# A ring of three output buffers and a pair of input buffers in the last stage of an attention and mixture-of-experts kernel

## The chip, the cores and the metric

The kernel runs on one core of a Trainium2 chip, as one program. The metric is the device time of one execution in microseconds (us). The three timed runs of the kernel before gave 2246.77, 2247.07 and 2249.94 us; the median is 2247.07.

## The reference

A linear-attention block is followed by a feed-forward block with 32 routed experts and one shared expert, over 8192 tokens (T = 4 x 2048) of 512 values. What the changed stage computes is the end of the feed-forward block, cut here to its core:

```python
x = x + layernorm(attention(layernorm(x)))          # this x is stored as "x1"
xn = layernorm(x)
acc = sum over the chosen experts                    # the stages before leave it in "acc"
out = acc + silu(xn @ sw1.T) * (xn @ sw3.T) @ sw2.T  # the shared expert, 512 -> 256 -> 512
return x + layernorm(out)
```

## The kernel before, in words

Six stages run one after the other, each in a block of its own that ends in a barrier of all engines. The last one is `combine_stage` (L1418). It takes the tokens in NG = 16 groups of G = 512. For a group n:

- SyncE (SP) issues three loads of 1 MB: `xT[n]` (the normalised tokens, transposed, as a high and a low float16 part, from `xT2`; L1461), `total[n]` (the experts' sum, from `acc`; L1464), and `x1[n]` (the residual; L1468). SP issues them in this order and waits in this order too, so a wait ahead of one load holds every later load back.
- TensorE runs `up(n)` (L1490 to 1498): 32 matmuls of 512 columns, out of `xT[n]`, into the banks `gates` and `ups`. Then `down(n)` (L1500 to 1509): 16 matmuls into `ys`. Its order is up(0), and then for each n: up(n+1), down(n).
- ScalarE computes the silu (L1526) and the high part of the hidden values (L1532), scales `total` by the norm (L1537) and issues the store of `x1[n]` to `out`, 1 MB, on its own DMA queue (L1543).
- VectorE multiplies gate and up (L1572), makes the low part (L1577), adds `ys` to `total` (L1584), takes the statistics (L1589, L1594), and adds `total` into `x1` (`add(n)`, L1608), which counts `out_ready` up. Its order in the loop is: hidden(n+1, ·), include(n, ·), measure(n, ·), and add(n-1) close to the end of round n.
- GpSimd computes the inverse root of the variances (L1479, L1481).

`xT`, `total` and `x1` each have RING = 4 buffers, and group n uses number n % 4. So SP waits for three things from n = 4 on: `xT[n]` for the end of up(n-4) (`up_ready`, L1460), `total[n]` for add(n-4) (`out_ready`, L1463), and `x1[n]` until the store of group n-4 has landed (`out_stored`, L1467).

Of the kernel before, what the change touches and what calls it, by code (L numbers as in the profile page):

```python
# [5 lines left out]
P = 128  # L6
# [7 lines left out]
G = 512  # L14
NG = T // G
A = G // P
EC = E // P
# [14 lines left out]
F16 = mybir.dt.float16  # L32
# [1176 lines left out]
def expert_stage(nc, io, keep):  # L1209

    with ExitStack() as ctx:
        t = Tools(nc, ctx, "s6")
        IC = I // P
        RING, AHEAD = 6, 3
        w1, w3 = (t.pair(n, [P, EC, I], BF16) for n in ("w1", "w3"))
        w2 = t.pair("w2", [P, IC, E], BF16)
        slot = [t.sb(f"slot{r}", [P, A, 2], U32) for r in range(RING)]
        rows = [t.sb(f"rows{r}", [P, A, 2 * E], F16) for r in range(AHEAD)]
# [10 lines left out]
        gathered = [t.sem(f"gathered{r}") for r in range(AHEAD)]  # L1229
        slot_loaded = [t.sem(f"slot_loaded{r}") for r in range(RING)]  # L1230
        cleared, turned_ready, xT_ready, up_ready, gate_ready, h_ready, high_ready, low_ready = (
# [7 lines left out]
        def _(sp):  # L1239
            def load_slot(e):  # L1240
                if e >= RING:
                    sp.wait_ge(added[(e - RING) % 2], 16 * A * ((e - RING) // 2 + 1))
                sp.dma_start(slot[e % RING][:], filled[e]).then_inc(slot_loaded[e % RING], 16)

# [174 lines left out]
def combine_stage(nc, io, keep):  # L1419
# [5 lines left out]
    with ExitStack() as ctx:  # L1425
        t = Tools(nc, ctx, "s7")
        IC = I // P
        RING = 4
        w1, w3, w2 = t.sb("w1", [P, EC, I], BF16), t.sb("w3", [P, EC, I], BF16), t.sb("w2", [P, IC, E], BF16)
        xT = [t.sb(f"xT{r}", [P, 2, EC, G], F16) for r in range(RING)]  # L1430
        gate, h = t.pair("gate", [P, G]), t.pair("h", [P, G])
        parts = t.pair("parts", [P, IC, 2, G], F16)
        total = [t.sb(f"total{r}", [P, A, E]) for r in range(RING)]
# [4 lines left out]
        ups = [t.psum(f"ups{b}") for b in range(2)]  # L1438
        ys = [t.psum(f"ys{b}") for b in range(2)]
        w_loaded = t.sem("w_loaded")  # L1440
        xT_loaded = [t.sem(f"xT_loaded{r}") for r in range(RING)]
        acc_loaded, x1_loaded, out_stored = (
            [t.sem(f"{n}{r}") for r in range(RING)] for n in ("acc_loaded", "x1_loaded", "out_stored"))
        up_ready, gate_ready, h_ready, high_ready, low_ready, y_ready, y_used, w2_ready = (
            t.sem(n) for n in ("up_ready", "gate_ready", "h_ready", "high_ready", "low_ready", "y_ready", "y_used",
                               "w2_ready"))
# [5 lines left out]
        @block.sync  # L1452
        def _(sp):
            sp.dma_start(w1[:], io["sw1"].rearrange("(c p) i -> p c i", p=P)).then_inc(w_loaded, 16)
            sp.dma_start(w3[:], io["sw3"].rearrange("(c p) i -> p c i", p=P)).then_inc(w_loaded, 16)
            sp.dma_start(w2[:], io["sw2"].rearrange("(c p) i -> p c i", p=P)).then_inc(w_loaded, 16)
            for n in range(NG):
                r = n % RING
                if n >= RING:
                    sp.wait_ge(up_ready, IC * (n - RING + 1))  # L1460
                sp.dma_start(xT[r][:].rearrange("p s c q -> p (s c q)"), io["xT2"][n]).then_inc(xT_loaded[r], 16)  # L1461
                if n >= RING:
                    sp.wait_ge(out_ready, n - RING + 1)  # L1463
                sp.dma_start(total[r][:], io["acc"][n * G:(n + 1) * G, :].rearrange("(a p) e -> p a e", p=P)  # L1464
                             ).then_inc(acc_loaded[r], 16)
                if n >= RING:
                    sp.wait_ge(out_stored[r], 16 * (n // RING))  # L1467
                sp.dma_start(x1[r][:], io["x1"][n * G:(n + 1) * G, :].rearrange("(a p) e -> p a e", p=P)  # L1468
                             ).then_inc(x1_loaded[r], 16)
# [13 lines left out]
        @block.tensor  # L1483
        def _(pe):
            pe.wait_ge(w_loaded, 48)
            pe.wait_ge(w2_ready, 1)

            def up(n):
                pe.wait_ge(xT_loaded[n % RING], 16 * (n // RING) + 16)
                for i in range(IC):  # L1490
                    if n >= 1:
                        pe.wait_ge(h_ready, IC * (n - 1) + i + 1)
                    for bank, w in ((gates[i], w1), (ups[i], w3)):
                        for c in range(EC):
                            for s in range(2):
                                mm = nc.tensor.matmul(bank[:], w[:, c, i * P:(i + 1) * P], xT[n % RING][:, s, c, :],  # L1496
                                                      start=(c == 0 and s == 0), stop=(c == EC - 1 and s == 1))
                    mm.then_inc(up_ready, 1)

            def down(n):  # L1500
                pe.wait_ge(low_ready, IC * (n + 1))
                for a in range(A):
                    if A * n + a >= 2:
                        pe.wait_ge(y_used, A * n + a - 1)
                    for i in range(IC):
                        for s in range(2):
                            mm = nc.tensor.matmul(ys[a % 2][:], parts[n % 2][:, i, s, a * P:(a + 1) * P], w2[:, i, :],  # L1507
                                                  start=(i == 0 and s == 0), stop=(i == IC - 1 and s == 1))
                    mm.then_inc(y_ready, 1)

            up(0)
            for n in range(NG):
                if n + 1 < NG:
                    up(n + 1)
                down(n)
# [142 lines left out]
def build(nc, io):  # L1658
    for name, (shape, dt) in SCRATCH.items():
        io[name] = nc.dram_tensor(f"{name}_dram", shape, dt, kind="Internal").ap()  # L1660
    with ExitStack() as ctx:
        keep = {n: ctx.enter_context(nc.sbuf_tensor(f"keep_{n}", s, d)) for n, (s, d) in CONSTS.items()}
        keep["wo"] = ctx.enter_context(nc.sbuf_tensor("keep_wo", [P, 2, EC, E], F16))
        keep["feat"] = ctx.enter_context(nc.sbuf_tensor("keep_feat", [KR, H, M], F16))
        keep["ahead"] = ctx.enter_context(nc.sbuf_tensor("keep_ahead", [KR, H, G], F16))
        keep["ahead_loaded"] = Tools(nc, ctx, "keep").sem("ahead_loaded")
        with ExitStack() as weights:
            keep["wqkv"] = weights.enter_context(nc.sbuf_tensor("keep_wqkv", [P, 2, EC, 3 * E], F16))
            setup_stage(nc, io, keep)
            project_stage(nc, io, keep)  # L1670
        with ExitStack() as sums:
            for name in ("sumv", "sumk"):
                keep[name] = sums.enter_context(nc.sbuf_tensor(f"keep_{name}", [P, C, H, D], F32))
            sums_stage(nc, io, keep)
            attend_and_route_stage(nc, io, keep)
        expert_stage(nc, io, keep)
        combine_stage(nc, io, keep)
# [63 lines left out]
```

## Time and profile before

| | us |
|---|---|
| median of the timed runs | 2247.07 |
| the profiled execution, its own time | 2246.77 |
| its span | 2244.9 |
| the last stage in it, from the first load's issue to the end | 234.3 |

The span runs from the first to the last instruction of the profiled execution. Each engine has a timeline in us from the span's start. A number in square brackets behind an instruction is how long its engine stood idle before it, and what released it. SPq and ACTq are the sequencers of SyncE and ScalarE: a row of theirs is the issue of a DMA, and the transfer itself ends later. PE is TensorE, DVE is VectorE. The stages ahead of the last one are not touched by the change.

### The profile page before, as it was taken

The page shows a single profiled execution, that of the slowest core. Times are in us where ns is not written, and L with a number is a line of the kernel's source. Part 1 is how long each engine was busy: PE and PEld are TensorE (multiplying, and loading weights), DVE is VectorE, ACT ScalarE, POOL GpSimd, SP SyncE. Part 2 cuts the span into 40 slices and gives each one's busy share as a digit, 9 for nine tenths or more (in the row PEclk, how much of TensorE's full clock was granted, in tenths as well). Part 3 has the DMA queues.
Part 4 walks back from the last instruction along what each step waited for, and adds up shares of the span by engine and source line. Part 5 has one row for each costly group of instructions (what it writes and reads, how often), then busy time and mean ns, then how long its engine had stood idle before and what let it go on. Part 6 is the DMA issues. An engine that isn't in the chain of part 4 may idle for free. (4 is left out here: it accounts for less than half of the span.)

```text
span 2244.9 us, 33633 instructions
## 1 busy us (share of the span) xinstructions
PE 1848.0 (82%) x12931; PEld 890.3 (40%) x12976; DVE 1254.2 (56%) x2226; ACT 1123.7 (50%) x1369; POOL 782.5 (35%) x715
## 2 busy tenths in 40 slices
PE   3999999999979998898788787612999999939885
PEld 3444444444437786133222232311444444414331
DVE  5566666666650000378788888851334444426776
ACT  2555555554525665677676675412444444413342
POOL 0000000000000000025677677875587888730100
PEclk9999999999998999999899998755999999979997
DMA  5352525255328886677876764423589999868895
GB/s 173 112 198 100 198 100 199 99 196 167 124 104 211 206 210 163 165 199 161 230 196 191 217 195 134 150 94 86 118 166 204 213 218 198 191 123 312 305 332 206
DMA packets 215407, 402.00 MB, mean 179 GB/s; under 512 B 29652, under 2 KB 108884, under 8 KB 198624
## 3 DMA queue, kind: packets, MB, share of 16 engines
q1 hardware_dynamic: 110800, 221.36, 34.7%
q10 hardware_dynamic: 67584, 122.17, 15.9%
q0 software_dynamic: 36864, 56.32, 12.9%
q8 instruction: 103, 1.69, 0.3%
q14 instruction: 56, 0.46, 0.1%
HBM read 236.54 MB, written 174.46 MB: 183 GB/s over the span
## 5 line engine op out<-in xcount | busy, mean ns | idle before, releaser
L315 PE MATMUL s_proj<-s_xT,keep_wqkv 128*128 128x512 f16 x1536 | 341.8, 379 | 0.0
L1192 POOL DMA_INDIRECT slot_dram<-s_filled,s_slots x256 | 291.9, 1140 | 83.2 <-issue 79.2
L1278 POOL DMA_INDIRECT acc_dram<-s_y,s_slot x128 | 200.4, 1566 | 77.5 <-DVE s_y L1407 37.9
L834 PE MATMUL s_y<-keep_wo,s_at_hl 128*128 128x512 f16 x768 | 194.4, 407 | 37.0 <-ACT s_z L925 35.8
L315 PEld LDWEIGHTS s_proj<-s_xT,keep_wqkv 128*128 128x128 f16 x1536 | 147.8, 98 | 183.2 <-issue 12.6
L294 PE MATMUL s_proj<-keep_wqkv,s_xT 128*128 128x512 f16 x768 | 179.0, 391 | 32.7 <-ACT s_xT L462 32.7
L358 POOL TENSOR_SCALAR s_rstd<-s_mv 128x4 f32<-128x4 f32 x16 | 16.0, 998 | 519.0 <-DVE s_mv L373 519.0
L406 DVE TENSOR_TENSOR s_by_cos<-s_proj,s_table 128x1024 f32<-128x1024 f32 x64 | 78.4, 1224 | 186.7 <-PE s_proj L315 186.7
L478 ACT ACTIVATE s_hl<-s_rot 128x1024 f16<-128x1024 f32 x64 | 67.6, 1057 | 224.8 <-DVE s_rot L419 224.8
L611 ACT ACTIVATE s_phi<-s_logits 128x1024 f32<-128x1024 f32 x128 | 131.1, 1024 | 85.6 <-PE s_logits L632 85.6
L904 ACT ACTIVATE s_phi<-s_logits 128x1024 f32<-128x1024 f32 x128 | 131.2, 1025 | 78.2 <-PE s_logits L803 77.5
L1357 ACT ACTIVATE s_xT<-s_turned 128x1024 f16<-128x1024 f16 x128 | 123.4, 1019 | 77.8 <-PE s_turned L1304 77.8
L1267 POOL DMA_INDIRECT s_rows<-rows_dram,s_slot x128 | 137.6, 1075 | 51.1 <-issue 35.6
L1393 DVE SCALAR_TENSOR_TENSOR s_h<-s_gate,s_ups 128x512 f32<-128x512 f32 x64 | 44.0, 687 | 184.4 <-ACT s_gate L1369 184.4
L834 PEld LDWEIGHTS s_y<-keep_wo,s_at_hl 128*128 128x128 f16 x768 | 74.1, 103 | 176.9 <-ACT s_z L925 67.7
L1304 PE MATMUL s_turned<-keep_ident,s_rows 128*128 128x128 f16 x1024 | 79.6, 222 | 77.9 <-DMA s_rows<-rows_dram,s_slot 64.3
L672 PE MATMUL s_parts<-s_phi,s_v 128*33 128x128 f32 x2048 | 138.8, 278 | 3.3 <-DMA s_v<-v_dram 2.3
L1319 PE MATMUL s_gates<-s_xT,s_w 128*128 128x512 f16 x512 | 124.4, 387 | 9.9 <-ACT s_xT L1357 9.9
L1332 PE MATMUL s_ys<-s_w,s_parts 128*128 128x512 bf16 x481 | 124.4, 380 | 3.5 <-DVE s_y L1407 1.7
L294 PEld LDWEIGHTS s_proj<-keep_wqkv,s_xT 128*128 128x128 f16 x768 | 75.1, 100 | 129.5 <-ACT s_xT L462 40.3
L1319 PE MATMUL s_ups<-s_xT,s_w 128*128 128x512 f16 x512 | 122.1, 382 | 0.0
L1369 ACT ACTIVATE s_gate<-s_gates 128x512 f32<-128x512 f32 x64 | 38.2, 597 | 167.3 <-PE s_ups L1319 167.3
(156 smaller groups left out, 3339.2 us busy)
## 6 DMA issues: line engine op xcount, KB each, us to landing
s_x<-x_in SPq DMA_DIRECT2D x32, 1024.0 KB, 8.1
qk_dram<-s_hl ACTq DMA_DIRECT2D x32, 1024.0 KB, 5.9
keep_ahead<-qk_dram SPq DMA_DIRECT2D x48, 512.0 KB
s_w<-W_in SPq DMA_DIRECT2D x96, 256.0 KB, 3.7
acc_dram<-s_zero SPq DMA_DIRECT2D x17, 1024.0 KB, 11.5
v_dram<-s_v ACTq DMA_DIRECT2D x16, 1056.0 KB, 5.9
s_v<-v_dram SPq DMA_DIRECT2D x16, 1056.0 KB, 11.0
s_spread<-share_dram SPq DMA_DIRECT2D x64, 256.0 KB
```

The lines of the kernel that those rows point to most:

```text
L294: mm = nc.tensor.matmul(proj[half][:, 512 * b:512 * b + 512], left, right, start=(c == 0 and i == 0), stop=(c == EC - 1 and i == 2))
L315: mm = nc.tensor.matmul(out[:, 512 * b:512 * b + 512], left, right, start=(c == 0 and i == 0), stop=(c == EC - 1 and i == 2))
L611: nc.scalar.activation(phi[n % 2][:].rearrange("p h m -> p (h m)"), logits[n % 2][:], ACT.Exp, scale=1.0 / M_SCALE).then_inc(phi_ready, 1)
L672: mm = nc.tensor.matmul(parts[ch % 2][at:at + D + 1, h // 2 * M:(h // 2 + 1) * M], v[n % 2][:, a * H + h, :], phi[half][:, h % HALF, :], s ...
L834: mm = nc.tensor.matmul(y[m % 2][:], at_hl[n % 2][:, s, c, a * P:(a + 1) * P], keep["wo"][:, w, c, :], start=(c == 0 and i == 0), stop=(c ...
L904: nc.scalar.activation(phi[m % PHIS][:].rearrange("p h q -> p (h q)"), logits[:], ACT.Exp, scale=1.0 / M_SCALE).then_inc(phi_ready, 1)
L1192: nc.gpsimd.indirect_dma_start(out=io["slot"], out_offset=bass.IndirectOffsetOnAxis(ap=slots[n % 2][:, a * K + j:a * K + j + 1], axis=0), ...
L1267: nc.gpsimd.indirect_dma_start(out=rows[r][:, a, :], out_offset=None, in_=io["rows"], in_offset=bass.IndirectOffsetOnAxis(ap=slot[e % RING ...
L1278: nc.gpsimd.indirect_dma_start(out=io["acc"], out_offset=bass.IndirectOffsetOnAxis(ap=slot[e % RING][:, a, 0:1], axis=0), in_=y[e % 2][:, ...
L1319: mm = nc.tensor.matmul(bank[:], w[:, c, i * P:(i + 1) * P], xT[k][:, s, c, :], start=(c == 0 and s == 0), stop=(c == EC - 1 and s == 1))
L1332: mm = nc.tensor.matmul(ys[a % 2][:], parts[k][:, i, s, a * P:(a + 1) * P], w2[k][:, i, :], start=(i == 0 and s == 0), stop=(i == IC - 1 a ...
L1357: nc.scalar.activation(xT[k][:, :, :, a * P:(a + 1) * P], turned[a % 2][:].bitcast(F16).rearrange("p (s c q) -> p s c q", s=2, c=EC), ACT. ...
```

## The change

RING goes from 4 to 3, so `total` and `x1` have three buffers each and their waits look three groups back instead of four. `xT` no longer follows RING: it becomes a pair, group n uses number n % 2, and its load waits for the end of up(n-2). On every engine the instructions and their order stay the same; what changes is what the loads of SP wait for, and which buffer they use.

```diff
-        RING = 4
+        RING = 3
-        xT = [t.sb(f"xT{r}", [P, 2, EC, G], F16) for r in range(RING)]
+        xT = t.pair("xT", [P, 2, EC, G], F16)
-        xT_loaded = [t.sem(f"xT_loaded{r}") for r in range(RING)]
+        xT_loaded = [t.sem(f"xT_loaded{k}") for k in range(2)]
             for n in range(NG):
                 r = n % RING
-                if n >= RING:
-                    sp.wait_ge(up_ready, IC * (n - RING + 1))
-                sp.dma_start(xT[r][:].rearrange("p s c q -> p (s c q)"), io["xT2"][n]).then_inc(xT_loaded[r], 16)
+                if n >= 2:
+                    sp.wait_ge(up_ready, IC * (n - 1))
+                sp.dma_start(xT[n % 2][:].rearrange("p s c q -> p (s c q)"), io["xT2"][n]).then_inc(xT_loaded[n % 2], 16)
                 if n >= RING:
                     sp.wait_ge(out_ready, n - RING + 1)
                 sp.dma_start(total[r][:], io["acc"][n * G:(n + 1) * G, :].rearrange("(a p) e -> p a e", p=P)
...
             def up(n):
-                pe.wait_ge(xT_loaded[n % RING], 16 * (n // RING) + 16)
+                pe.wait_ge(xT_loaded[n % 2], 16 * (n // 2) + 16)
...
-                                mm = nc.tensor.matmul(bank[:], w[:, c, i * P:(i + 1) * P], xT[n % RING][:, s, c, :],
+                                mm = nc.tensor.matmul(bank[:], w[:, c, i * P:(i + 1) * P], xT[n % 2][:, s, c, :],
```

## Rows read from the trace of the kernel before

**Rows 1.** Busy time by stretch: stretch, its length, busy us (count) by engine; clock, DMA, GB/s.

```profile
2009.60:2243.90 234.30, 179.52 (x754) 73.78 (x768) 160.83 (x288) 83.33 (x129) 20.37 (x33) 0.90 0.80 290
2088.18:2091.57 3.39, 3.38 (x8) 1.20 (x9) 1.89 (x7) 0.00 (x0) 1.26 (x2) 0.50 1.02 363
2153.83:2165.28 11.45, 10.65 (x49) 4.51 (x49) 9.94 (x19) 4.62 (x8) 1.26 (x2) 1.00 0.86 290
2191.96:2204.93 12.97, 12.00 (x47) 4.94 (x49) 7.44 (x14) 4.93 (x8) 1.27 (x2) 0.88 1.00 383
```

**Rows 2.** Waits between 2037 and 2205: us in total, times, longest.

```profile
PE s_gates L1496 <- DMA s_xT<-xT_dram: 12.1, 6, 4.2
```

**Rows 3.** Chain of work that ended last: start, us, what.

```profile
2065.65 11.31 DMA out_dram<-s_x
2077.39 10.75 DMA s_xT<-xT_dram
2088.18 3.60 PE s_gates L1496 x8
...
2118.17 11.46 DMA out_dram<-s_x
2129.65 0.36 SPq L1468
2130.05 10.86 DMA s_xT<-xT_dram
2140.95 3.32 PE s_gates L1496 x8
```

**Rows 4.** Timeline of TensorE: first matmuls of up(7) and up(9).

```profile
2101.84 1.89 PE L1496 MATMUL s_gates<-s_xT,s_w 128*128 128x512 f16 x8
...
2125.09 1.90 PE L1496 MATMUL s_gates<-s_xT,s_w 128*128 128x512 f16 x8 [0.20 <-DMA s_xT<-xT_dram]
```

**Rows 5.** Timeline of the DMA issues: store(4), x1(8), xT(9), store(8), store(12).

```profile
2106.72 0.46 ACTq L1543 DMA_DIRECT2D out_dram<-s_x  x1
...
2116.03 0.36 SPq L1468 DMA_DIRECT2D s_x<-x_dram  x1
2116.43 0.50 SPq L1461 DMA_DIRECT2D s_xT<-xT_dram  x1
...
2158.72 0.46 ACTq L1543 DMA_DIRECT2D out_dram<-s_x  x1
...
2209.82 0.38 ACTq L1543 DMA_DIRECT2D out_dram<-s_x  x1
```

**Rows 6.** Timeline of the start: xT(2) and xT(3) issued, up(2) begins.

```profile
2017.84 3.16 SPq L1461 DMA_DIRECT2D s_xT<-xT_dram  x1
...
2025.97 4.61 SPq L1461 DMA_DIRECT2D s_xT<-xT_dram  x1
...
2037.87 1.89 PE L1496 MATMUL s_gates<-s_xT,s_w 128*128 128x512 f16 x8
```

**Rows 7.** Landing of the xT(2) load issued at 2017.84.

```profile
DMA to landing us min/median/max: 15.9/15.9/15.9
```

**Rows 8.** Timeline of the first return of a buffer, store(0) to up(5).

```profile
2054.20 0.36 SPq L1464 DMA_DIRECT2D s_total<-acc_dram  x1
2054.21 0.47 ACTq L1543 DMA_DIRECT2D out_dram<-s_x  x1
...
2060.76 1.89 PE L1496 MATMUL s_gates<-s_xT,s_w 128*128 128x512 f16 x8
...
2063.08 0.36 SPq L1468 DMA_DIRECT2D s_x<-x_dram  x1
...
2063.48 0.51 SPq L1461 DMA_DIRECT2D s_xT<-xT_dram  x1
...
2072.63 1.90 PE L1496 MATMUL s_gates<-s_xT,s_w 128*128 128x512 f16 x8 [0.26 <-DMA s_xT<-xT_dram]
```

**Rows 9.** Landings: the xT load of 2169.36, and the last store of the program.

```profile
DMA to landing us min/median/max: 8.4/8.4/8.4
...
DMA to landing us min/median/max: 4.3/4.3/4.3
```

## The prediction, made before the changed kernel ran

> **What bounds the kernel now.** Only the last stage is touched, so I read that stage and leave the rest alone. I began with the busy times by stretch [rows 1]: the stage takes 234.30 us for 16 groups, TensorE is the busiest engine with 179.52, and a group that nothing disturbs takes 11.45 us (up(11) to up(12)), of which TensorE is busy 10.65 at full clock (1.00, 2.4 GHz). Then I asked who waits [rows 2]: between 2037 and 2205 us TensorE waits 12.1 us, in 6 places, for one thing only, the load of xT. The stage is thus bound by TensorE with its partner VectorE, except where a load of xT comes late.
>
> Why does it come late? The chain of waits says so [rows 3]: a store to `out` of 11.31 us, then a load of xT of 10.75 us, then the matmuls of up; the same again with 11.46 and 10.86 us. Between the store's landing and the issue of xT stands only the issue of x1 (2129.65, 0.36 us). SP issues in program order, x1(n) waits for the store of group n-4, and xT(n+1) stands behind x1(n). So xT(n+1) can't leave before store(n-4) has landed, though its own buffer has long been free. That is a loop: up(k+2) begins; some time later add(k) is done and store(k) leaves; it lands; x1(k+4) and xT(k+5) leave; xT(k+5) lands; up(k+5) begins. The loop goes from up(k+2) to up(k+5), three groups. I checked it where TensorE visibly waited, in three terms:
>
> S, from the start of up(k+2) to the issue of store(k). Warm: up(7) at 2101.84 [rows 4] to 2118.17 [rows 3], 16.33 us. After a stall the clock is lower: in the 3.39 us after the stall before up(6) it is 0.50 (1.2 GHz) [rows 1], and S is 2106.72 - 2088.18 = 18.54, 2158.72 - 2140.95 = 17.77, 2209.82 - 2191.96 = 17.86 [rows 1, 3, 5]; mean 18.06.
>
> Ls, from the store's issue to the issue of x1: 2063.08 - 2054.21 = 8.87 [rows 8], 2116.03 - 2106.72 = 9.31 [rows 5], and 11.31 and 11.46 where x1 and xT were already under way [rows 3].
>
> Lx, from the issue of xT to up's first matmul, with the 0.40 between x1 and xT set apart: 2072.63 - 2063.48 = 9.15 [rows 8], 2125.09 - 2116.43 = 8.66 [rows 4, 5], one of 8.4 to landing [rows 9], and 10.86 [rows 3].
>
> up(6) to up(9) is then 18.54 + 9.31 + 0.40 + 8.66 = 36.91 us, which is 2125.09 - 2088.18. up(7) to up(10) is 16.33 + 11.48 + 0.40 + 10.90 = 39.11. Over three groups that is 12.3 to 13.0 us each, a little above the 11.45 of the engines: the loop and the engines are nearly level in the kernel before.
>
> **The change part by part.** No instruction is added, removed or moved on any engine; only waits and buffers change.
>
> RING 3 on x1 and total. x1(n) now waits for store(n-3), so the same loop closes over two groups, from up(k+2) to up(k+4). Its terms stay: nothing in the diff shortens S, a store or a load. Two groups of compute are 22.9 us, and the loop wants about 36. This is where the cost lies.
>
> First return. total(3) and x1(3) are the first to wait. total(3) leaves with store(0) at 2054.20, x1(3) when store(0) has landed, 2063.08, xT(4) at 2063.48, and store(1) leaves at 2065.65 as before. This is the traffic that x1(4) and xT(5) had in those rows [rows 8], so xT(4) lands for 2072.63. up(4) began at 2060.76; it is 11.87 us late.
>
> Then the loop. At 2072.63 the clock has fallen, so store(2) leaves 18.06 later, at 2090.7. It shares the DMA engines with total(5) alone, as store(0) did with total(4): Ls = 8.87, to 2099.6. xT(6) leaves at 2100.0. Meanwhile xT(5), issued about 2077.4 after store(1)'s 11.31 us, lands near 2086, just when TensorE is free after up(4) and down(3) (13.0 us with the lower clock, as up(14) to up(15) [rows 1]). So up(5) runs warm behind up(4), and store(3) leaves at 2086 + 16.33 = 2102.3, 2.7 us after x1(5), as store(1) left 2.57 us after x1(4) in the rows. Lx is therefore 8.4 to 9.15; I take 8.8. up(6) begins at 2108.8: up(4) to up(6) is 18.06 + 8.87 + 0.40 + 8.8 = 36.1 us; I take 36.2 with the release. The odd groups' own loop, 16.33 + 11.4 + 0.40 + about 7.7 for an xT with nothing beside it (my estimate: 9.15 less some of what store(1) and total(5) took of the engines), is 35.8 and doesn't decide. So the stage goes in pairs: a long stall of about 10 us, two groups close together, again.
>
> Sum. up(14) begins at 2072.63 + 5 x 36.2 = 2253.6, up(15) 13.0 later at 2266.6, where before it began at 2204.93 [rows 1]: 61.7 us later. From there to the end nothing in the rows waits for a load (total(15) leaves with store(12) some 5 us after up(15) begins and has until add-time, 18 us), so the tail keeps its 39 us. The span is 2244.9 + 61.7 = 2306.6, the execution is 1.9 above its span, 2308.5, and the timed median is 0.3 above the profiled execution: 2309 us.
>
> The pair of xT. The wait for up(n-2) costs nothing later on: xT(6) leaves at 2100, when up(4) has been over for 20 us. What hides it is the later wait on x1. At the start it counts: xT(2), issued at 2017.84 and landed 15.9 us later, at 2033.7 [rows 6, 7], must now wait for up(0), to about 2026.4. But SP's queue then still holds the loads of groups 0 and 1, so xT(2) would have come behind them anyway. From 2026.4 with an Lx of 8.66 it lands at 2035.1, and up(2) begins at 2037.87 [rows 6]: 2.8 us of cover. Without the cover, with an Lx of 10.9 plus another queued load, some 2 us would show. xT(3) leaves at 2033.5 with 15.8 us before up(3). Value 0, ends 0 and +2. A gain is excluded, since up(2) waits for TensorE.
>
> Bounds of the loop. From below: S stays 16.33, that is, the clock never falls: 34.5 a pair. From above: store and load as in the crowded case of the rows, with xT at 10.9 us and S 16.33: 39.1. Against bandwidth as a bound, one group moves 4 MB, and the stage has stretches of 383 GB/s [rows 1], 11 us for 4.2 million bytes; a pair has 36 us for its two.
>
> A store on an empty machine lands in 4.3 us [rows 9], one with a load of total beside it in 8.87 [rows 8]. The Trainium skill, "DMA: Bandwidth & Descriptors", section "Queues, rings and completion order", says that each DMA engine takes packets in turn from every queue that has work. By that, a store paired with an equal load ends with it, and the trace agrees, since 8.87 is about twice 4.3.
>
> **The rivals.** A: the forecast, 2309.
>
> B, the loop as crowded as in its worst case: 39.1 a pair. up(14) at 2072.63 + 195.5 = 2268.1, up(15) 13.0 later, 76.2 us late: 2323. For it: two chains, even and odd, share the engines. Against it: the crowded load of xT had store, x1 and total all leaving within 1 us of it, and here the even and odd stores are some 12 and 24 us apart.
>
> C, the clock stays up, or the loads get quicker by as much on the emptier machine: 34.5 a pair, up(15) at 2258.1, 53.2 late: 2300. For it: on average the DMA engines move less. Against: three of three stalls of 2.5 us or more are followed by a longer S.
>
> D, paid once: up(4) is late by 11.9 us and from then on the spacing is as before: 2259. It needs a loop of three groups, and ring 3 has none that long.
>
> E, not slower: the loads and stores were slow because four groups were in flight. With three, store and xT together fall to what two undisturbed rounds allow. The place is the pair of landings at L1543 and L1461; the spacing before is (2204.93 - 2037.87) / 13 = 12.85 us a group, so the point is 2 x 12.85 - 16.33 - 0.40 = 9.0 us for Ls and Lx together. At that point the time is 2247, and below it shorter by at most the 12.1 us that TensorE waits [rows 2]: 2235. For it: a lone store takes 4.3 us [rows 9], which leaves 4.7 for xT. Against it: the least crowded Ls beside a load of total is 8.87, Lx was never under 8.4, and total(n) is released by the same add as the store, so the two always leave together.
>
> TensorE's 12.1 us of waits show how little of the loads is exposed with four buffers. The Trainium skill, "Trainium Kernel Development and Optimization", section "Best Practices", advises to double-buffer so that DMA overlaps compute. Taken as a promise that two buffers of xT and three of the others hide the transfers, it gives E, 2247. The waits above speak against it, since here the buffer is held by a store as well.
>
> **How the numbers follow.** A 0.63, B 0.14, C 0.14, D 0.03, E 0.06, a third of E being a real gain. A's own range is 2304 to 2315 (35.3 to 37.3 a pair, and up to 2 us at the start). For 8 in 10 it reaches to C's 2300 and a little under, and to just short of B's 2323: 2298 to 2321. A measurement of this kernel can tell 0.2%, about 4.5 us, from no change. Faster 0.02, same 0.04, slower 0.94.
>
> **What would show it.** Right: TensorE waits for xT before about six groups (4, 6, 8, 10, 12, 14), some 10 us each; up(4) at about 2072.6; starts of up two groups apart by 36; the chain of waits runs store, xT, up over and over with even stores of about 9 us; the stage's mean rate falls from 290 to about 230 GB/s; the clock is low after every long stall; the stage is about 296 us. Wrong: stalls spread evenly over all groups would mean that the odd chain has its own delay (the sum moves little); a pair spacing near 39 is B, near 34.5 is C, near 26 is E; up(2) or up(3) waiting for xT means that the pair costs at the start; a tail longer than 39 us that total(15) or x1(15) came late.

## The result, and the profile after

The changed kernel took 2307.03 us (median of four runs, 2304.46 to 2310.68); the kernel before, in the same rounds, 2246.92. The ratio is 1.0271, with a 95% interval of 1.0246 to 1.0297. It was forecast at 2309. Measured once more beside another kernel, with five rounds, the ratio was 1.0281 [1.0267, 1.0295].

The profiled execution of the changed kernel has a span of 2299.8 us, 54.9 more than before. That is less than the timed 60 us, since the last stage begins at 2004.08 in this trace and at 2009.60 in the one before, though nothing ahead of it was edited. So I compare the stage with itself, from its first load's issue to the end of the span. It takes 2299.80 - 2004.08 = 295.72 us. The stretch of 234.30 us for the kernel before [rows 1] stops at 2243.90, 1.0 us ahead of the end of its span; measured to the same point the stage took 2244.9 - 2009.60 = 235.3. So it is 60.4 us longer, close to the timed difference (60.1). This is the view of busy time by stretch for the changed kernel, with the columns of [rows 1]: the whole stage, the first 3.39 us after the second stall, and up(14) to up(15).

```profile
2004.08:2299.80 295.72, 189.60 (x768) 75.55 (x768) 161.32 (x288) 83.08 (x129) 20.35 (x33) 0.82 0.65 230
...
2103.41:2106.80 3.39, 3.39 (x9) 1.25 (x10) 0.00 (x0) 0.00 (x0) 0.00 (x0) 0.55 1.05 407
...
2246.66:2259.89 13.23, 12.41 (x49) 4.84 (x49) 4.33 (x8) 5.05 (x8) 0.00 (x0) 0.88 0.80 296
```

VectorE, ScalarE and GpSimd are as busy as before (161.32, 83.08 and 20.35 us), TensorE is 10 us busier for the same matmuls, at a mean granted clock of 0.82 in place of 0.90, and the rate fell from 290 to 230 GB/s. The waits between 2030 and 2260 us name the rest.

```profile
PE s_gates L1496 <- DMA s_xT<-xT_dram: 63.8, 6, 11.4
```

There are six waits, as in [rows 2], but they now hold 63.8 us instead of 12.1. The 51.7 us more of waiting and the 10.1 us more of busy TensorE make 61.8, against the 60.4 of the stage; TensorE's other idle time is 1.4 us shorter. The timeline of the changed kernel shows one turn of the loop.

```profile
2049.65 0.36 SPq L1464 DMA_DIRECT2D s_total<-acc_dram  x1
2049.66 0.47 ACTq L1543 DMA_DIRECT2D out_dram<-s_x  x1
...
2058.52 0.54 SPq L1461 DMA_DIRECT2D s_xT<-xT_dram  x1
...
2067.17 3.60 PE L1496 MATMUL s_gates<-s_xT,s_w 128*128 128x512 f16 x8 [10.79 <-DMA s_xT<-xT_dram]
...
2081.31 1.90 PE L1496 MATMUL s_gates<-s_xT,s_w 128*128 128x512 f16 x8
...
2086.04 0.36 SPq L1464 DMA_DIRECT2D s_total<-acc_dram  x1
2086.04 0.46 ACTq L1543 DMA_DIRECT2D out_dram<-s_x  x1
2094.53 0.36 SPq L1468 DMA_DIRECT2D s_x<-x_dram  x1
2094.93 0.50 SPq L1461 DMA_DIRECT2D s_xT<-xT_dram  x1
...
2103.41 3.39 PE L1496 MATMUL s_gates<-s_xT,s_w 128*128 128x512 f16 x8 [10.48 <-DMA s_xT<-xT_dram]
...
2116.63 1.90 PE L1496 MATMUL s_gates<-s_xT,s_w 128*128 128x512 f16 x8
```

up(4) begins at 2067.17, up(5) at 2081.31, up(6) at 2103.41, up(7) at 2116.63: a long stall before every even group, none that counts before the odd ones. up(4) begins 63.09 us after the stage's first load; before, up(5) with the same traffic began 63.03 after it. The chain of waits turns through the same three things as in [rows 3], now once in two groups:

```profile
2086.04 8.47 DMA out_dram<-s_x
...
2094.93 8.43 DMA s_xT<-xT_dram
2103.41 3.39 PE s_gates L1496 x8
...
2121.24 8.38 DMA out_dram<-s_x
...
2130.04 8.28 DMA s_xT<-xT_dram
2138.36 3.59 PE s_gates L1496 x8
```

### The profile page after: what moved, and what is told of

It reads as the page before. It is cut to its first block and busy times, and to the rows that moved or that the text cites. A ratio compares the mean times of both kernels' runs of the same rounds, so it can differ in the third digit from the quotient of the medians.

```text
span 2299.8 us, 33677 instructions
## 1 busy us (share of the span) xinstructions
PE 1851.5 (81%) x12976; PEld 889.3 (39%) x12976; DVE 1254.8 (55%) x2226; ACT 1123.4 (49%) x1369; POOL 783.1 (34%) x715
## 5 line engine op out<-in xcount | busy, mean ns | idle before, releaser
L834 PE MATMUL s_y<-keep_wo,s_at_hl 128*128 128x512 f16 x768 | 186.7, 395 | 40.2 <-ACT s_z L925 39.0
L315 PEld LDWEIGHTS s_proj<-s_xT,keep_wqkv 128*128 128x128 f16 x1536 | 147.8, 98 | 183.2 <-issue 12.6
L1496 PE MATMUL s_gates<-s_xT,s_w 128*128 128x512 f16 x256 | 71.9, 432 | 96.6 <-DMA s_xT<-xT_dram 96.4
L1332 PE MATMUL s_ys<-s_w,s_parts 128*128 128x512 bf16 x512 | 131.1, 380 | 1.9 <-DVE s_y L1407 1.7
L1319 PE MATMUL s_gates<-s_xT,s_w 128*128 128x512 f16 x512 | 124.4, 387 | 9.9 <-ACT s_xT L1357 9.9
```

The source lines that it names most:

```text
L315: mm = nc.tensor.matmul(out[:, 512 * b:512 * b + 512], left, right, start=(c == 0 and i == 0), stop=(c == EC - 1 and i == 2))
L834: mm = nc.tensor.matmul(y[m % 2][:], at_hl[n % 2][:, s, c, a * P:(a + 1) * P], keep["wo"][:, w, c, :], start=(c == 0 and i == 0), stop=(c ...
L1332: mm = nc.tensor.matmul(ys[a % 2][:], parts[k][:, i, s, a * P:(a + 1) * P], w2[k][:, i, :], start=(i == 0 and s == 0), stop=(i == IC - 1 a ...
```

## The experiments

My theory was that the two-group loop through the store, the load of x1 and the load of xT carries the whole cost. The rivals were that the pair of xT, or the three buffers of total, carry a part, and that the clock or the traffic explain it. Every ratio below is to the kernel before in the same rounds. The edits are shown against the changed kernel, unless said otherwise, and are cut to the lines that matter; "..." marks a cut.

**xT keeps four buffers, total and x1 have three.**

```diff
-        RING = 3
+        RING, XR = 3, 4
...
-        xT = t.pair("xT", [P, 2, EC, G], F16)
+        xT = [t.sb(f"xT{r}", [P, 2, EC, G], F16) for r in range(XR)]
...
-                if n >= 2:
-                    sp.wait_ge(up_ready, IC * (n - 1))
...
+                if n >= XR:
+                    sp.wait_ge(up_ready, IC * (n - XR + 1))
```

> Ring of 3 for total and x1, but xT keeps its four buffers. Theory (the whole cost is that x1(n) waits for the store of group n-3, and xT stands behind it): the same as the changed kernel, 2307 us, within 5. Rival (the pair of xT carries a good part of it): clearly nearer to 2247, say under 2290.

Measured: 2305.26 us, ratio 1.0295 [1.0276, 1.0314].

```profile
2067.70 3.60 PE L1496 MATMUL s_gates<-s_xT,s_w 128*128 128x512 f16 x8 [10.89 <-DMA s_xT<-xT_dram]
...
2247.74 3.59 PE L1496 MATMUL s_gates<-s_xT,s_w 128*128 128x512 f16 x8 [10.81 <-DMA s_xT<-xT_dram]
```

From up(4) at 2067.70 to up(14) at 2247.74 there are 36.0 us for two groups, as in the changed kernel (2246.66 - 2067.17 over five pairs is 35.9). Two more buffers of xT buy nothing.

**xT a pair, total and x1 keep four.**

```diff
-        RING = 3
+        RING, XR = 4, 2
...
-        xT = t.pair("xT", [P, 2, EC, G], F16)
+        xT = [t.sb(f"xT{r}", [P, 2, EC, G], F16) for r in range(XR)]
```

> Ring of 4 for total and x1 as before, and only xT becomes a pair. Theory: the pair of xT is covered, 2247 us, 0 to 2 more. Rival (the pair carries a good part): 2260 or more, with TensorE waiting for xT before up(2) or up(3).

Measured: 2241.92 us against 2241.16, ratio 1.0006 [0.9994, 1.0017]. The pair costs nothing that can be measured. up(2) and up(3) follow at 11.45 us without a wait.

**Only x1 has three buffers.** xT is a pair, total has four.

```diff
-        RING = 3
+        RING, RX, XR = 4, 3, 2
...
-                if n >= RING:
-                    sp.wait_ge(out_stored[r], 16 * (n // RING))
...
+                if n >= RX:
+                    sp.wait_ge(out_stored[n % RX], 16 * (n // RX))
```

> xT a pair, x1 three buffers, total four. Theory (the loop closes through the store and x1): TensorE still stalls before every second up and the two-group spacing stays far above the 25.7 us of the kernel before. But total(n) now leaves right behind xT(n) and no longer with a store, so an even store is alone and lands in about 4.5 instead of 8.9 us, while xT has a total behind it (up to 10.9 us): about 18.1 + 4.5 + 0.4 + 9.5 = 32.5 us a pair, 2285 to 2300 in all. Rival (it is the three buffers of total that cost): 2247.

Measured: 2272.7 us, ratio 1.0148 [1.013, 1.0167], below the range I gave. The mechanism is the one expected, and the size was off. One turn in its timeline:

```profile
2062.37 3.21 PE L1496 MATMUL s_gates<-s_xT,s_w 128*128 128x512 f16 x8 [6.11 <-DMA s_xT<-xT_dram]
...
2080.02 0.38 ACTq L1543 DMA_DIRECT2D out_dram<-s_x  x1
2084.29 0.36 SPq L1468 DMA_DIRECT2D s_x<-x_dram  x1
2084.69 0.50 SPq L1461 DMA_DIRECT2D s_xT<-xT_dram  x1
2085.24 0.43 SPq L1464 DMA_DIRECT2D s_total<-acc_dram  x1
...
2092.28 3.59 PE L1496 MATMUL s_gates<-s_xT,s_w 128*128 128x512 f16 x8 [4.84 <-DMA s_xT<-xT_dram]
```

The store left alone at 2080.02 and had landed by 2084.29, 4.3 us later. xT took 7.59 us to the first matmul, not 9.5, though total's load left right behind it on the same queue. The pair is 30.6 us over five pairs, where I expected 32.5.

**Only total has three buffers.** xT is a pair, x1 has four.

```diff
-        RING = 3
+        RING, RX, XR = 3, 4, 2
...
                 if n >= RING:
                     sp.wait_ge(out_ready, n - RING + 1)
...
-                if n >= RING:
-                    sp.wait_ge(out_stored[r], 16 * (n // RING))
...
+                if n >= RX:
+                    sp.wait_ge(out_stored[n % RX], 16 * (n // RX))
```

> xT a pair, total three buffers, x1 four. Theory: the loop through the store spans three groups again. What is left is xT(n+1) behind total(n) behind add(n-3): 16.3 + 0.4 + 9 to 11 us for two groups, 13 to 14 us a group against 12.85 before: 2247 to 2262, my value 2256. Rival (three buffers of total are what costs): 2300 or more.

Measured: 2282.78 us, ratio 1.0197 [1.0176, 1.0217]. Expected was 2256 at a guess and 2262 at most, so this missed clearly, and it costs more than three buffers of x1 alone. Its timeline:

```profile
2082.09 0.36 SPq L1464 DMA_DIRECT2D s_total<-acc_dram  x1
2082.09 0.46 ACTq L1543 DMA_DIRECT2D out_dram<-s_x  x1
2082.49 0.51 SPq L1468 DMA_DIRECT2D s_x<-x_dram  x1
2083.04 0.63 SPq L1461 DMA_DIRECT2D s_xT<-xT_dram  x1
...
2095.60 3.55 PE L1496 MATMUL s_gates<-s_xT,s_w 128*128 128x512 f16 x8 [6.79 <-DMA s_xT<-xT_dram]
```

The end of add(2) at 2082.09 releases the load of total(5) and the store of group 2 together. x1(5) finds its buffer free and follows, then xT(6): four transfers of 1 MB within 1 us, and xT takes 12.56 us to up(6). up(4) had begun at 2063.33 (another low clock, S 18.76). The two groups take 18.76 + 0.95 + 12.56 = 32.3 us. So the wait of total on add(n-3) closes a loop of two groups by itself, through S and xT, without any store in it. Over the five pairs up(4) to up(14) the mean is 32.5 us, with 12.6 to 13.3 us for xT. I had written its form down but gave it an S at full clock and a landing of 9 to 11 us.

**The same, with xT(n+1) issued between total(n) and x1(n).** Here `load_xT(n)` waits for the end of up(n-2) and then issues the load.

```diff
+                if n <= 3:
+                    load_xT(n)
                 if n >= RING:
                     sp.wait_ge(out_ready, n - RING + 1)
...
+                if 3 <= n < NG - 1:
+                    load_xT(n + 1)
...
+                if n >= RX:
+                    sp.wait_ge(out_stored[n % RX], 16 * (n // RX))
```

> Three buffers of total, four of x1, and xT(n+1) issued between total(n) and x1(n) in place of behind x1(n). In the kernel with three buffers of total and four of x1 the loads total(n), x1(n), xT(n+1) and a store all left within 1 us and xT took about 13 us. Theory (the wait on add(n-3) ahead of xT is a loop of two groups of its own, and the crowd of four transfers made it long): xT now has one load fewer ahead of it and takes 10 to 11 us, S is 18 to 18.8, the pair is 29 to 30 us in place of 32.5, so 12 to 17 us less than that kernel, ratio about 1.013. Rival (something else in the three buffers of total costs): no change, 1.020.

Measured: 2264.78 us, ratio 1.0101 [1.0083, 1.0118]. One turn in its timeline, and then up(8) with the store of group 6 that follows it:

```profile
2078.38 0.36 SPq L1468 DMA_DIRECT2D s_total<-acc_dram  x1
2078.78 0.51 SPq L1460 DMA_DIRECT2D s_xT<-xT_dram  x1
...
2089.38 3.60 PE L1502 MATMUL s_gates<-s_xT,s_w 128*128 128x512 f16 x8 [4.27 <-DMA s_xT<-xT_dram]
...
2119.67 3.59 PE L1502 MATMUL s_gates<-s_xT,s_w 128*128 128x512 f16 x8 [4.48 <-DMA s_xT<-xT_dram]
...
2138.97 0.46 ACTq L1549 DMA_DIRECT2D out_dram<-s_x  x1
```

xT leaves at 2078.78 and up(6) begins at 2089.38, 10.6 us later. The first three pairs are 29.47, 30.29 and 30.19 us; the mean of the five from up(4) to up(14) is 29.7 where it was 32.5. With one load fewer ahead of xT the loop is 2.7 us shorter for two groups, and it is still a loop. The medians are 18 us apart, a little more than the 12 to 17 expected.

**The stalls filled with matmuls.** The changed kernel, with matmuls ahead of every second up, into a bank that nothing reads.

```diff
+        spare = t.psum("spare")
...
             def up(n):
+                if n >= 4 and n % 2 == 0:
+                    for _ in range(44):
+                        nc.tensor.matmul(spare[:], w2[:, 0, 0:P], w2[:, 1, :], start=True, stop=True)
                 pe.wait_ge(xT_loaded[n % 2], 16 * (n // 2) + 16)
```

> The changed kernel, with 44 matmuls of 512 columns into a bank that nobody reads ahead of up(4), up(6), ... up(14). They fill about 9.5 us of each 10.5 us stall, and nothing else changes. Theory (a fallen clock lengthens S from 16.33 to 18.06 us in every second round): the spacing of two groups goes from 36 to about 34.4, six stalls, so 8 to 10 us less than the changed kernel, 2298. Rival (the lower clock after a stall costs nothing, since stores and loads set the pace): 2307, or more if the extra matmuls delay up.

Measured: 2298.29 us, ratio 1.0243 [1.0228, 1.0259]. That lies at the edge of the changed kernel's interval, so both ran again in the same rounds.

> The changed kernel once more, to stand beside the next one in the same rounds: 1.027 of the kernel before.

> The 44 matmuls in the stalls once more, beside the changed kernel. In the first trace the spacing of two groups was 34.29 us against 35.9: 8 us over five pairs, and some 1 to 2 at the first stall. Theory (the lower clock costs): 0.003 to 0.004 less in the ratio than the changed kernel. Rival (no cost): the same ratio.

Measured: 2304.34 us, 1.0281 [1.0267, 1.0295], for the changed kernel; 2295.74 us, 1.0252 [1.0236, 1.0268], with the extra matmuls. The medians differ by 8.6 us, as expected. The intervals of the two ratios touch at their ends, but the slowest of the five runs with the extra matmuls (2300.92) is below the fastest of the five without (2302.45). The granted clock between up(4) and up(14), by stretch, first of the kernel with the extra matmuls:

```profile
2066.39:2237.84 171.45, 157.19 (x700) 66.84 (x701) 100.62 (x180) 50.48 (x80) 12.64 (x20) 0.99 0.69 244
```

and of the changed kernel, up to up(15):

```profile
2067.17:2259.89 192.72, 131.25 (x529) 52.24 (x529) 104.64 (x188) 56.11 (x88) 12.65 (x20) 0.84 0.68 238
```

The clock stays at 0.99 instead of 0.84. Store(2) leaves 2082.73 - 2066.39 = 16.34 us after up(4), where it was 18.87, and two groups take 34.29 us instead of 35.9. In the traces of the second pair of runs it is 34.89 against 36.46, again 1.6 us. A kernel with 264 useless matmuls is the faster one, since the time they take was idle anyway. The gain is not the whole of what the clock costs: the time from an even up to the store fell by 2.1 us in the mean (18.48 to 16.34), but four of the five later even groups began only when the last extra matmul was over, up(8) and up(14) as late as 10.45 and 9.60 us after the issue of their xT (8.26 to 8.92 in the changed kernel).

**No load of total from group 3 on.** Those loads are left out; the sums use what lies in the buffers, so the output is not the right one and only the time counts.

```diff
                 if n >= RING:
                     sp.wait_ge(out_ready, n - RING + 1)
-                sp.dma_start(total[r][:], io["acc"][n * G:(n + 1) * G, :].rearrange("(a p) e -> p a e", p=P)
-                             ).then_inc(acc_loaded[r], 16)
+                else:
+                    sp.dma_start(total[r][:], io["acc"][n * G:(n + 1) * G, :].rearrange("(a p) e -> p a e", p=P)
+                                 ).then_inc(acc_loaded[r], 16)
...
-                dve.wait_ge(acc_loaded[n % RING], 16 * (n // RING) + 16)
+                dve.wait_ge(acc_loaded[n % RING], 16)
```

> The changed kernel without the loads of total from group 3 on (their values are left over from earlier groups, the waits for add stay). Theory (a store lands in 8.9 us only because a load of total leaves with it): the even store lands in about 4.5 us and the spacing of two groups is 18.1 + 4.5 + 0.4 + 8 = 31 us in place of 36: 2272 to 2280. Rival (the store takes its time whatever is beside it, or the engines' spacing takes over): 2300 or more, or 2247 and less.

Measured: 2274.01 us, ratio 1.0131 [1.0115, 1.0146].

```profile
2086.62 0.38 ACTq L1544 DMA_DIRECT2D out_dram<-s_x  x1
2090.94 0.36 SPq L1469 DMA_DIRECT2D s_x<-x_dram  x1
2091.34 0.51 SPq L1461 DMA_DIRECT2D s_xT<-xT_dram  x1
...
2098.85 3.59 PE L1497 MATMUL s_gates<-s_xT,s_w 128*128 128x512 f16 x8 [5.51 <-DMA s_xT<-xT_dram]
```

Store(2) leaves at 2086.62 and x1(5) at 2090.94, 4.3 us later, and two groups take 31.3 us. The rival that a store takes its 8.4 us whatever is beside it falls: half of that time is the load of total that leaves with it.

**xT issued two groups ahead, with the three buffers and the pair of the changed kernel.**

```diff
+            for n in range(NG):
+                r = n % RING
+                if n < 3:
+                    load_xT(n)
                 if n >= RING:
                     sp.wait_ge(out_ready, n - RING + 1)
...
+                if 3 <= n < NG - 2:
+                    load_xT(n + 2)
                 if n >= RING:
                     sp.wait_ge(out_stored[r], 16 * (n // RING))
...
+                if n == 2:
+                    load_xT(3)
+                    load_xT(4)
```

> The changed kernel, with its three buffers and its pair of xT, but SP issues xT(n+2) between total(n) and x1(n) from n = 3 on, so xT no longer stands behind the wait for the store of the group just ahead. Theory (it is SP's order of waits, not the count of buffers, that costs): the loop through the store spans four groups, engines and DMA set the pace with 11.45 us a group: 2229, at most 2240 if the loads are late now and then, so faster than both kernels. Rival (three buffers of x1 and total are too few in themselves): 2290 or more.

Measured: 2227.71 us, ratio 0.9922 [0.9908, 0.9935]: faster than both kernels. In its timeline xT(7) leaves at 2082.93, not behind x1(5), which goes at 2092.42, and the groups follow each other without a wait for xT:

```profile
2082.93 0.33 SPq L1460 DMA_DIRECT2D s_xT<-xT_dram  x1
2092.42 0.36 SPq L1474 DMA_DIRECT2D s_x<-x_dram  x1
...
2098.72 1.89 PE L1505 MATMUL s_gates<-s_xT,s_w 128*128 128x512 f16 x8
...
2105.82 0.33 SPq L1460 DMA_DIRECT2D s_xT<-xT_dram  x1
2110.17 1.89 PE L1505 MATMUL s_gates<-s_xT,s_w 128*128 128x512 f16 x8
...
2114.48 0.36 SPq L1474 DMA_DIRECT2D s_x<-x_dram  x1
...
2121.61 1.89 PE L1505 MATMUL s_gates<-s_xT,s_w 128*128 128x512 f16 x8
```

These are up(7), up(8) and up(9), 11.45 and 11.44 us apart; xT(9) leaves at 2105.82, 15.8 us before it is wanted. By stretch, from up(3) to up(15):

```profile
2052.93:2190.29 137.36, 128.35 (x577) 54.36 (x576) 119.31 (x217) 61.43 (x96) 15.17 (x24) 1.00 0.93 342
```

Twelve groups in 137.36 us, the full clock, 342 GB/s.

**The same order of issue with four buffers of total and x1.** The edit is RING = 4 in the kernel just shown.

> The same order of issue with four buffers of total and x1 and the pair of xT. Theory: as with three buffers, 2229. Rival (the number of buffers still counts once the order is right): clearly faster than the same order with three.

Measured: 2226.07 us, ratio 0.9913 [0.9898, 0.9929]. The two intervals overlap, and here too the groups follow at 11.45 us. Once xT doesn't stand behind the store, the fourth buffer buys nothing that can be measured.

## Why the prediction was right, and where it was not

- **The loop, and that it closes over two groups.** Right. The four terms of the five turns up(4) to up(14), means from the trace: S 18.48 (17.83 to 19.11) where I took 18.06; Ls 8.49 where I took 8.87; 0.40; Lx 8.52 where I took 8.8. Together 35.9 against 36.2. The sum is better than its parts, and that is luck: S was 0.4 us too short and both transfers together 0.7 too long. S goes up and down from turn to turn without following the length of the stall ahead of it: 17.83 to 19.11 here, after stalls of 10.1 to 11.4 us, and 17.87 to 19.30 (mean 18.69) in the kernel with xT ahead of x1, after stalls of 4.2 to 4.5 us. The three rows I had were too few to show this spread.
- **First return.** Right: up(4) 63.09 us after the stage's start, against 63.03 by the rows.
- **up(5) warm, right behind up(4).** Right in its effect: 14.14 us behind (2081.31), I had 13.4, and store(3) left 16.34 us after it, as without a stall. Its xT had landed only just in time, 8.7 us after its issue (2072.57), where I had estimated 7.7 for a load with nothing beside it; one turn later the same load took 7.6. The odd groups' loop did not decide, but by a small margin: from up(5) on the odd loads of xT landed between nothing and some 1.6 us before their group began.
- **up(14) to up(15), and the tail.** 13.23 us against 13.0. From up(15) to the end of the span it is 39.9 us; before it was 2244.9 - 2204.93 = 40.0, since the 39 of the prediction goes only to 2243.90. The last store leaves 34.19 us after up(15), as before (34.18), so the tail is the same. Up(15) begins 60.5 us later from the stage's start than before, where I had 61.7.
- **The pair of xT costs nothing.** Right, by two runs: 1.0006 with the pair alone, and no gain with four buffers of xT beside the three of the others.
- **Where the prediction placed the cost was too narrow.** It said of RING 3 on x1 and total that x1's wait for the store "is where the cost lies", and it named no second loop. The runs show one: with four buffers of x1 and three of total the ratio is still 1.0197, and with three of x1 and four of total it is 1.0148, against 1.027 to 1.028 for both. The costs don't add, because in the changed kernel the store's landing comes later than the add that releases total, so only the longer loop is seen. Total's buffers also shape the longer one: its load leaves with the store and doubles the store's time. Had only x1's ring been cut, the prediction's 36.1 us a pair would have been 5.5 too long against the 30.6 measured.
- **Rival C, that the clock matters.** The clock did fall, and its price has the size of the rows' 1.73 us a turn: 8.6 us in the measured medians, 1.6 us for each of five pairs in the traces. **Rival B** (39.1 a pair) did not come about: no xT of an even group took longer than 8.92 us. **Rival E** needed a store and an xT of 9.0 us together; they took 17.0. Even without the loads of total, with a store of 4.3 us, two groups took 31.3 us, above the 25.7 of the kernel before. **Rival D**, paid once, falls with the same stall before each of six even groups.

Two things stay open. One is why S varies from turn to turn by up to 1.5 us. The other is why the last stage begins 5.5 us earlier in one trace than in the other. Nothing ahead of it was changed in any of these kernels, and in the traces of all of them it begins between 2002.3 and 2010.3.

## What to carry to other kernels

A ring's depth can't be judged by the buffer that it holds: follow one issuing queue in program order and ask which wait the next stage's input stands behind. Here that was the landing of a store, so the loop ran over compute, a store and the load of xT behind it, and one buffer fewer turned three groups of cover into two. The cure was not a fourth buffer but an order: the load that TensorE needs goes ahead of the wait that only VectorE needs, and two groups ahead of its use. Then three buffers and a pair do what four and four did not. The first half alone was not enough where it was tried, with four buffers of x1 and three of total: with xT(n+1) ahead of x1(n), but still behind total's wait on the add of three groups back, two groups took 29.7 us. Before counting a transfer's time, look at what is released by the same event and will leave with it.

## What the runs showed of the hardware that I had not expected

The time of a 1 MB transfer followed what left beside it closely. A store alone landed in 4.3 us, and with one load of total beside it in 8.4 to 8.8 in the changed kernel. A load of xT that left in the same microsecond as a store and behind two other loads needed 12.6 to 13.3 us to its matmul, and 10.5 to 10.8 when one of those loads was issued behind it. A load of total right behind xT on its own queue cost xT nothing that shows: 7.59 us in the run with four buffers of total, and 7.51 in the one without loads of total. And what a stall costs TensorE did not follow its length. The time from up to the store was 17.83 to 19.11 us after stalls of over 10 us, 17.87 to 19.30 after stalls of 4.2 to 4.5 us, and 16.33 to 16.35 in the kernels before and after the change where TensorE had not stalled.
